# Graph attention kernel: what runs between the three attention loops is rearranged

### What is the reference?

```python
def _gat_layer(x, src, dst, W, a_src, a_dst, b):
    h = (x @ W).reshape(N, H, C)
    alpha_s = jnp.einsum('nhc,hc->nh', h, a_src)
    alpha_d = jnp.einsum('nhc,hc->nh', h, a_dst)
    e = jax.nn.leaky_relu(alpha_s[src] + alpha_d[dst], 0.2)
    m = jax.ops.segment_max(e, dst, num_segments=N)
    m = jnp.where(jnp.isfinite(m), m, 0.0)
    ex = jnp.exp(e - m[dst])
    den = jax.ops.segment_sum(ex, dst, num_segments=N)
    alpha = ex / (den[dst] + 1e-16)
    msg = h[src] * alpha[:, :, None]
    out = jax.ops.segment_sum(msg, dst, num_segments=N)
    return out.reshape(N, H * C) + b
for l in range(3):
    x = jax.nn.relu(_gat_layer(x, src, dst, W[l], att_src[l], att_dst[l], bias[l]))
```

### Which lines change?

- The weights, attention vectors and biases of all three layers are loaded at the start of the kernel (48 small transfers) and their products with the attention vectors made there (`w_all`). A layer copies its own out with VectorE.
- The maxima over the partitions are taken by a TensorE transpose, a VectorE reduction and a matmul with a diagonal, in place of GpSimd's all-reduce.
- `u_row` was made by a Relu with bias, a cap and an exponential with scale 0.8; now it is one exponential of the matmul's result with scale and bias, and a clip between 1 and `E_TOP` by VectorE.
- `gain`, `knee` and the scaled features are made while the parts of `u_row` are; the scaled features go to a tile of their own (`h_gain`) in place of `h_sb`.
- The sums are copied, turned, divided, turned back and put through Relu in 8 groups of 1 to 4 blocks, the first two turned before the last step's matmuls; the matmuls of the last step are followed group by group.
- The loops over the 8 parts of `u_row` are unrolled.

```diff
+    PIECES = [(0, at, min(4, GB[0] - at), 4 + at // 4) for at in range(0, GB[0], 4)] +              [(1, GB[0] + q * GB[1] // GQ, GB[1] // GQ, q) for q in range(GQ)]
+    NP = len(PIECES)
...
             sp.wait_ge(s_turns, 1)
+            for l in range(LAYERS):
+                for h in range(HEADS):
+                    rows = slice(HS * h, HS * h + DH)
+                    sp.dma_start(heads(w_all[rows, l, 0:P])[:, :, 0:DH], heads(gat_w[l, DH * h:DH * h + DH, :])).then_inc(s_lw, 16)
+                    sp.dma_start(att_all[rows, l, h:h + 1], att_src[l, h:h + 1, :].rearrange("h c -> c h")).then_inc(s_lw, 16)
...
             with sp.Fori(0, LAYERS) as l:
-                sp.wait_ge(s_b2e, len(G4))
-                sp.wait_ge(s_layer, l + 1)
-                for h in range(HEADS):
...
             with pool.Fori(0, LAYERS) as l:
-                pool.wait_ge(s_ext, l + 1)
-                stand(pool)
-                nc.gpsimd.partition_all_reduce(extremes[:], extreme[:], P, RMAX).then_inc(s_ar, 1)
...
             with pe.Fori(0, LAYERS) as l:
-                pe.wait_ge(s_layer, l + 1)
-                pe.wait_ge(s_lw, (l + 1) * 16 * 4 * HEADS)
-                nc.tensor.transpose(psP[:, 0, 0:P], w_gat[:], ident[:]).then_inc(s_lp, 1)
...
+                pe.wait_ge(s_cat, l + 1)
+
+                ready = GQ
+                pe.wait_ge(s_feat, l * NP + ready)
...
-                with pe.Fori(0, NU) as i:
+                for i in range(NU):
                     for h in range(HEADS):
                         pe.wait_ge(s_adre, (l * NU + i) * HEADS + h + 1)
-                        nc.tensor.matmul(psS[:, h, 0:GW], wad[:, h, :], featT[:, bass.ds(i * GW, GW)],
+                        nc.tensor.matmul(psS[:, h, 0:GW], wad[:, h, :], featT[:, i * GW:(i + 1) * GW],
                                          start=True, stop=True).then_inc(s_adr, 1)
+                    if i == 0:
+
+                        pe.wait_ge(s_ext, l + 1)
+                        nc.tensor.transpose(acc[0:2 * HEADS + 1, 7, 0:P], extreme[:], ident[:]).then_inc(s_peak, 1)
+                        pe.wait_ge(s_diag, l + 1)
+                        nc.tensor.matmul(acc[:, 4, 0:2 * HEADS + 1], ones[0:2 * HEADS + 1, :], diag[0:2 * HEADS + 1, :],
+                                         start=True, stop=True).then_inc(s_peak, 1)
...
+                        if n == END:
+
+                            pe.wait_ge(s_chosen, (f * len(GAT_STEPS) + n) * SIDE)
+                            pe.wait_ge(s_side, f * len(GAT_STEPS) + n)
+                            to_targets(0)
+                            to_targets(1)
...
+                    for q in range(GQ):
+                        to_features(q)
+                        to_targets(GQ + q)
+                    for q in range(GQ):
+                        to_features(GQ + q)
...
                 def bend(i):
                     for h in range(HEADS):
                         act.wait_ge(s_adr, (l * NU + i) * HEADS + h + 1)
-                        nc.scalar.activation(u_row[:, h, bass.ds(i * GW, GW)], psS[:, h, 0:GW], ACT.Relu, bias=extremes[:, h:h + 1]
+                        nc.scalar.activation(u_row[:, h, i * GW:(i + 1) * GW], psS[:, h, 0:GW], ACT.Exp, scale=0.8, bias=lift8[:, h:h + 1]
                                              ).then_inc(s_adre, 1)
 
-                def grow(i):
-                    act.wait_ge(s_cap, l * NU + i + 1)
-                    u = u_row[:, :, bass.ds(i * GW, GW)]
-                    nc.scalar.activation(u, u, ACT.Exp, scale=0.8).then_inc(s_u, 1)
...
+                for i in range(NU):
+                    dve.wait_ge(s_adre, (l * NU + i + 1) * HEADS + HEADS)
+                    u = u_row[:, :, i * GW:(i + 1) * GW]
+                    nc.vector.tensor_scalar(u, u, 1.0, E_TOP, ALU.max, ALU.min).then_inc(s_u, 1)
...
-                    dve.wait_ge(s_turned, f + 1)
-                    sums = turned_sums.rearrange("p b (h c) -> p b h c", h=HEADS)
-                    link_fast(nc.vector.tensor_scalar(rden[:], sums[:, :, :, DH], 1e-30, None, ALU.max))
...
+                    for j, (_, at, k, to) in enumerate(PIECES):
+                        dve.wait_ge(s_turned, f * NP + j + 1)
+                        sums = acc[:, to, 0:k * P].rearrange("p (b h c) -> p b h c", b=k, h=HEADS)
+                        r = rden[:, at:at + k, :]
+                        nc.vector.tensor_scalar(r, sums[:, :, :, DH], 1e-30, None, ALU.max).then_inc(s_own, 1)
+                        dve.wait_ge(s_own, 2 * (f * NP + j) + 1)
+                        nc.vector.reciprocal(r, r).then_inc(s_own, 1)
+                        dve.wait_ge(s_own, 2 * (f * NP + j) + 2)
+                        nc.vector.tensor_tensor(wide(h_gain[:, at:at + k, :]), sums[:, :, :, 0:DH],
+                                                r.unsqueeze(3).to_broadcast([P, k, HEADS, DH]), ALU.mult).then_inc(s_quot, 1)
```

More of the change, by code:

```diff
@@ L23 @@
 E_HI = 22026.465794806718
+E_TOP = 7.016735912097631e20
 def build(nc, x, src, dst, q_w, k_w, v_w, gat_w, att_src, att_dst, gat_b, out):
@@ L118, in build @@
         square = outT[:, 0:NB * D].rearrange("p (b f) -> p b f", f=D)
-        w_gat = sb("w_gat", [P, P], F32)
         w_gatT = sb("w_gatT", [P, P], F32)
-        att_blk = sb("att_blk", [P, 2 * HEADS], F32)
+        w_all = sb("w_all", [P, LAYERS, HC], F32)
+        att_all = sb("att_all", [P, LAYERS, 2 * HEADS], F32)
+        bias_all = sb("bias_all", [P, LAYERS], F32)
         bias = sb("bias", [P, 1], F32)
+        peak = sb("peak", [P, 1], F32)
+        diag = sb("diag", [P, 2 * HEADS + 1], F32)
+        lift8 = sb("lift8", [P, HEADS], F32)
         eps = sb("eps", [P, 1], F32)
@@ L287, in build @@
         s_lpe = sem("s_lpe")
+        s_cat = sem("s_cat")
         s_wad = sem("s_wad")
+        s_peak = sem("s_peak")
+        s_diag = sem("s_diag")
+        s_sums = sem("s_sums")
+        s_tail = sem("s_tail")
+        s_turned = sem("s_turned")
+        s_back = sem("s_back")
+        s_quot = sem("s_quot")
         s_ad = sem("s_ad")
@@ L299, in build @@
         s_relu = sem("s_relu")
-        s_layer = sem("s_layer")
+        s_feat = sem("s_feat")
         s_f = sem("s_f")
@@ L313, in build @@
         s_gain = sem("s_gain")
-        s_cap = sem("s_cap")
         s_u = sem("s_u")
@@ L336, in build, with pieces_for @@
         zero32 = zero16[:].bitcast(F32)
+        def pieces_for(b):
+            return next(j + 1 for j, (_, at, k, _) in enumerate(PIECES) if at + k > b)
         def heads(ap):
@@ L388, in _ @@
             sp.wait_ge(s_turns, 1)
+            for l in range(LAYERS):
[3 more added lines that the diff above has]
+                    sp.dma_start(att_all[rows, l, h:h + 1], att_src[l, h:h + 1, :].rearrange("h c -> c h")).then_inc(s_lw, 16)
+                    sp.dma_start(att_all[rows, l, HEADS + h:HEADS + h + 1], att_dst[l, h:h + 1, :].rearrange("h c -> c h")).then_inc(s_lw, 16)
+                    sp.dma_start(bias_all[rows, l:l + 1], gat_b[l:l + 1, DH * h:DH * h + DH].rearrange("l c -> c l")).then_inc(s_lw, 16)
             sp.dma_start(snaps[:, WH, :], zero16[:].bitcast(F32)[:, 0:P]).then_inc(s_zrow, 16)
@@ L594, in _ @@
                 last.then_inc(s_pm, 1)
+                m += 1
+            pe.wait_ge(s_lw, 16 * 4 * HEADS * LAYERS)
+            for l in range(LAYERS):
+                nc.tensor.transpose(bank(m)[:, 0:P], w_all[:, l, 0:P], ident[:]).then_inc(s_pm, 1)
+                m += 1
+                pe.wait_ge(s_pe, m)
+                nc.tensor.matmul(bank(m)[:, 0:2 * HEADS], w_gatT[:], att_all[:, l, :], start=True, stop=True).then_inc(s_pm, 1)
                 m += 1
@@ L760, in _ @@
             with pe.Fori(0, LAYERS) as l:
-                pe.wait_ge(s_layer, l + 1)
-                pe.wait_ge(s_lw, (l + 1) * 16 * 4 * HEADS)
-                nc.tensor.transpose(psP[:, 0, 0:P], w_gat[:], ident[:]).then_inc(s_lp, 1)
-                pe.wait_ge(s_lpe, l * LPREP + 1)
-                nc.tensor.matmul(psP[:, 1, 0:2 * HEADS], w_gatT[:], att_blk[:], start=True, stop=True).then_inc(s_lp, 1)
-                pe.wait_ge(s_lpe, l * LPREP + 2)
+                pe.wait_ge(s_cat, l + 1)
+                ready = GQ
+                pe.wait_ge(s_feat, l * NP + ready)
                 for m, g, k in G3:
                     if m >= 2:
-                        pe.wait_ge(s_lpe, l * LPREP + 2 + 2 * (m - 1))
+                        pe.wait_ge(s_lpe, l * LPREP + 2 * (m - 1))
                     for b in range(k):
+                        if pieces_for(g + b) > ready:
+                            ready = pieces_for(g + b)
+                            pe.wait_ge(s_feat, l * NP + ready)
                         last = nc.tensor.matmul(psP[:, m % 2, b * HC:(b + 1) * HC], featT[:, (g + b) * P:(g + b + 1) * P],
@@ L833, in _, with add, to_targets, to_features @@
                     turn(1, *GAT_STEPS[1])
+                    pe.wait_ge(s_gain, l + 1)
+                    stand(pe)
+                    def add(n, q, h):
```

(123 more changed lines are left out.)

61 lines of the change are left out of this document (13 added, 48 removed).

### What did one profiled run look like?

How to read it: one execution, slowest core, us unless ns; L and a number is a source line. 1 busy time by engine, 2 the same in 40 slices (tenths; PEclk the granted TensorE clock), 3 DMA queues, 4 the chain that set the end, 5 groups by cost and what they waited for, 6 DMA issues and landing times.

```text
span 2327.5 us, 46498 instructions
## 1 busy us (share of the span) xinstructions
PE 1643.2 (71%) x16530; PEld 982.0 (42%) x16530; DVE 1975.3 (85%) x1656; ACT 1576.9 (68%) x2163; POOL 608.2 (26%) x297
## 2 busy tenths in 40 slices
PE   2432578888899999999956666765566765666663
PEld 1322258888555555555533222324222333323332
DVE  9788589999799999999971899981799991699995
ACT  1110058888687888788845788874888882888882
POOL 1000000000111111111100465650365660265551
PEclk7655789999899999999978799997899997799998
DMA  1000036655566666666610222210122210122220
GB/s 38 1 0 0 0 133 241 239 234 236 146 113 102 111 104 112 101 111 102 115 23 23 67 82 70 76 42 24 53 82 71 76 55 11 52 81 72 75 69 21
DMA packets 220497, 195.65 MB, mean 84 GB/s; under 512 B 103494, under 2 KB 184518, under 8 KB 220352
## 3 DMA queue, kind: packets, MB, share of 16 engines
q1 hardware_dynamic: 138352, 173.13, 23.2%
q0 software_dynamic: 82000, 20.49, 9.2%
HBM read 104.69 MB, written 88.85 MB: 83 GB/s over the span
## 4 chain that ended last, share of the span: by engine, by line
DVE 56%; issue 19%; PE 18%; ACT 3%; SPq 1%; DVEq 1%; DMA 0%; POOL 0%; ACTq 0%; POOLq 0%
DVE chosen L1419 24%; DVE wts L1253 6%; DVE hot L1213 6%; PE acc L682 6%; DVE key L1125 4%; DVE wts L1248 4%; DVE key L1126 3%; DVE cnt L1242 3%; PE acc L781 2%; PE acc L844 2%; PE acc L608 2%; PE acc L772 1%; PE acc L690 1%; ACT u_row L978 1%; PE acc L718 1%
## 5 line engine op out<-in xcount | busy, mean ns | idle before, releaser
L1419 DVE SCALAR_TENSOR_TENSOR chosen<-u_row,knee,acc 128x1664 f32<-128x1664 f32 (+1 forms) x450 | 807.5, 1875 | 19.4 <-ACT c_side L1042 15.4
L562 POOL TENSOR_TENSOR chosen<-chosen,c_side 128x1664 f32<-128x1664 f32 (+1 forms) x150 | 486.4, 3243 | 444.1 <-ACT chosen L1049 444.1
L844 PE MATMUL acc<-chosen,v_sb 128*32 128x384 f32 (+1 forms) x4800 | 450.0, 517 | 14.0 <-DVE chosen L1419 12.2
L535 POOL DMA_DIRECT2D counts<-cnt x125 | 110.7, 886 | 1062.7 <-DVE cnt L1242 803.6
L829 PE MATMUL acc<-ident,c 128*128 128x128 bf16 x1875 | 138.2, 227 | 275.0 <-DVE chosen L1419 245.5
L1046 ACT ACTIVATE chosen<-u_row,neg_knee 128x1664 f32<-128x1664 f32 (+1 forms) x150 | 244.4, 1629 | 100.2 <-PE acc L844 100.2
L1213 DVE TENSOR_TENSOR hot<-stair,vals 128x4096 bf16<-128x4096 bf16 x128 | 281.9, 2274 | 0.5 <-DVE hot L1204 0.5
L682 PE MATMUL acc<-hot 128*128 128x128 bf16 x4096 | 251.7, 220 | 32.1 <-DVE hot L1213 32.0
L829 PEld LDWEIGHTS acc<-ident,c 128*128 128x128 bf16 x1875 | 112.1, 102 | 379.4 <-DVE chosen L1419 346.7
L690 PE MATMUL acc<-qk_all 32*128 32x512 f32 x2000 | 248.9, 471 | 7.9 <-ACT wts L939 2.9
L682 PEld LDWEIGHTS acc<-hot 128*128 128x128 bf16 x4096 | 230.6, 98 | 53.3 <-ACT held L930 50.4
(11 more groups left out here) (195 smaller groups left out, 1674.7 us busy)
## 6 DMA issues: line engine op xcount, KB each, us to landing
snaps<-held SPq DMA_DIRECT2D x128, 512.0 KB, 3.3
r_in<-snaps SPq DMA_DIRECT2D x626, 64.0 KB, 2.1
c<-counts SPq DMA_DIRECT2D x75, 416.0 KB, 3.2
c<-counts SPq DMA_DIRECT2D x75, 384.0 KB, 3.1
counts<-cnt POOLq DMA_DIRECT2D x125, 160.0 KB, 3.5
out_dram<-chosen SPq DMA_DIRECT2D x1, 1152.0 KB
edge<-in_src_dram SPq DMA_DIRECT2D x1, 390.6 KB
edge<-in_dst_dram SPq DMA_DIRECT2D x1, 390.6 KB
```

Source lines behind the costliest of these rows:

```text
L562: nc.gpsimd.tensor_tensor(out_w, out_w, c_side[:, n % 2, 0:w], ALU.mult).then_inc(s_pooled, 1)
L844: last = nc.tensor.matmul(acc[HS * h:HS * h + HS, q, 0:w], h_sb[:, b, HS * h:HS * h + HS], chosen[:, (n * HEADS + h) % WS, q * w:(q + 1) * w],
L1419: nc.vector.scalar_tensor_tensor(chosen[:, (n * HEADS + h) % WS, 0:w], u_row[:, h, GFROM[c] * P:GFROM[c] * P + w], knee[:, b, h:h + 1], ps ...
```

### What were the times without the change?

| | before |
|---|---|
| median of three runs | 2331.65 us |
| profiled execution | 2329.14 us, span 2327.5 us |
| busy: PE / DVE / ACT / POOL | 1643.2 / 1975.3 / 1576.9 / 608.2 us |
| share of the chain that ended last | DVE 56%, issue 19%, PE 18%, ACT 3% |
| mean granted TensorE clock | 0.904 |

### What happened to the run time?

Run time went down by 4.5%.

The changed kernel takes 2225.72 us (median of 4 runs, 2224.50 to 2226.78) against 2331.48 for the kernel before: a ratio of 0.9545, 95% interval 0.9533 to 0.9557, 105.8 us less. The forecast was 2214 us with a range of 2196 to 2238. The profiled spans, one execution each, are 2222.9 and 2327.5 us, 104.6 apart.

A forecast was written before the change was run, and what follows sets the result against it. No engine bounds the stretches between GAT loops; their stages run serially. Savings of 40 us counted twice, 29 in the first layer and 10 at the end total about 119 us, giving 2214 us, range 2196 to 2238.

The forecast's parts named there:

- The account by stages: Between two GAT loops: stages run one after another, so shortening each saves its piece, 40 us in sum.
- Division in groups: After a loop: division and turning of the sums, 19.5 us, falls to 9.5 by overlapping the last matmuls, 10 saved.
- Weight load: Before the projection: the load and two small matmuls take 12.9 us; only a short copy remains, 12 saved.
- such losses in unrolled code: Unrolled layer body: code fetch stalls, with early transfers delaying the sort, cost over 120 us, about 2345 us; slower, chance 0.02.
- Projection: Projection in each layer: stays at 9 us, a microsecond less if TensorE has not idled before it.
- Extremes: From projection to end of all-reduce, some 7 us: small TensorE and VectorE steps take 2.5 after the reductions, 4 saved.
- Target row: Parts of the target row, 27 us: without the second exponential TensorE bounds them, about 22, 5 to 7 saved.
- From the row to the first weights: Last stage before a loop: factors and scaling move ahead; register loads, one turn and one copy remain, 5 us, 6 saved.
- Early loads free: Kernel start: 48 loads cost SP some 29 us of issue while VectorE sorts, before TensorE is needed, so nothing.

### Why was the prediction right, and where it was too high?

The kernel became 105.8 us faster (2331.5 to 2225.7 us). The stages of one stretch between two loops were forecast to save 40 us, all the stretches between, ahead of and behind the loops 119, and the time 2214 us; it lies in the range of 2196 to 2238. The account by stages was right, two things outside of it were not: what the engines do at the turn of the layer loop, and what a wait does to TensorE's clock.

**Main cause.** Between the three loops of the graph attention (GAT) layers nearly everything is one serial chain, and the change takes pieces out of it. The gaps between loops fell from 87.7 to 52.0 us, the gap before the first loop from 73.1 to 46.0, and the end from 44.8 to 35.6: 107.7 us in all, while the loops stayed at 817 us. With one part put back at a time the kernel slowed by 34.3 us for the weight loads in each layer (2260.1 us), 28.2 for the target row in three steps (2253.9), 17.7 for the maxima by GpSimd (2243.4), 17.4 for the division in one group (2243.1) and 5.8 for the scaling behind the row (2231.5). The largest single part is the weight loads. That is 103.4 together, but that it comes so near the whole is partly luck: the parts touch one another, the times hold some microseconds from outside of the gaps, and in the gaps alone the five add up to 97.5 of the 107.7 us.

**Division in groups, 10 us a gap forecast: right.** The stage went from 19.7 to 9.7 us.

**Weight load, 12 us forecast, 9.9 measured: the step that failed.** The forecast took it that only a short copy would remain. But VectorE, ScalarE and TensorE go back to the top of a long layer body there and stand 2.6 to 3.6 us before their first instruction. In the kernel before this could pass under the 12.9 us of loading; with the load gone it is on the path. With the three layers written out the stand disappeared, and the gap fell from 52.0 to 46.7 us. The first layer of the changed kernel, entered from above, has no such stand (its stage of weights takes 1.1 us). The forecast had looked for such losses in unrolled code, and they were in the loop that stayed. The DMA queues for instructions moved eight packets in the 15 us around the stand (1538 to 1553), seven of them from 1547 on, and one in the same 15 us of the kernel with the layers written out. That the stand is the time in which instructions are fetched again is argued from this and not shown: writing the layers out also removes the loop's jump and counter. The Trainium skill, page "Advanced Engine Details and Errata", section "ISA Cache", says that a sequencer keeps two lines of 256 instructions (more on TensorE). The packets and the run with written-out layers agree with a fetch of what is no longer held; no run here shows the size of the cache.

**Projection, 1 us forecast, 0.3 measured.** The forecast made this microsecond hang on a condition, that TensorE has not idled before the projection, and then counted it in full. TensorE had idled, 3.6 us at the loop turn, and the projection ran at a mean granted clock of 0.74. With the layers written out it ran at 1.00 and took 6.4 us in place of 8.8, so the condition was right and worth 2.4 us. The loop turn cost 3.0 us itself and 3.1 in the stage of the projection; the gap became only 5.3 us shorter without it, as the target row then took 1.6 us longer, with its first 16 matmuls at a clock of 0.76.

**Where the missing microseconds lie.** By the profiled spans 104.5 of the forecast 119 us came. Of the other 14.5, 4.3 lie in each gap between two GAT loops (2.1 weights, 0.7 projection, 1.1 from the row to the first weights, 0.4 the rest), 2.7 in the first gap and the end, 0.7 in the loops, and 2.5 ahead of all of them, where the profiled runs of like kernels differ by up to 4.9 us anyway.

**Extremes, 4 us forecast: right in the stage (7.3 to 3.5 us), too small in effect.** The forecast read some 7 us for this stage; the chain from which it read shows 8.0 from the projection's last matmul to the end of the all-reduce, and the windows 7.3. With the maxima by GpSimd put back each later gap grew by 6.1 us: 3.8 for the stage, and 2.3 for the target row behind it, as TensorE came back from the wait at half clock (0.50, 1.2 GHz). The forecast counted this slow start as the target row's. The Trainium skill, page "TensorE: Matmul & The Clock Gate", section "HAM oscillation — how this bites in real kernels", describes this pattern for waits on a DMA, short bursts of matmuls with waits between them that each start cold; this trace agrees for a wait on GpSimd, with 1.00 before the wait and 0.50 behind it.

**Target row, 5 to 7 us forecast: right in size, 6.8 (27.3 to 20.5), and in part by luck.** With the maxima by GpSimd put back the row's 56 matmuls took 21.4 us in place of 19.1, so 2.3 of the 6.8 come from the clock and belong to the extremes, which leaves 4.5 for the single exponential. TensorE sets the pace of the row now, 2.69 us for 8 matmuls. That the scaling could go under the row depends on the single exponential: with Relu, cap and exponential put back, ScalarE waited 3.6 us for the cap behind the scaling on VectorE, and the row took 29.9 us.

**From the row to the first weights, 6 us forecast, 4.9 measured.** With the scaling out of the way TensorE still stands 2.84 us before the first turn, where its code has three register loads and a branch. So the early scaling is worth only 1.9 us a gap.

**Early loads free: right.** The 48 transfers at the start were issued from 13.9 to 40.8 us, 27 us where 29 were forecast, and TensorE's last product of them ended near 46 us, ahead of the sort's first matmul at 57.6 (57.2 before).

### What carries over to other kernels?

A long wait in a serial stretch hides whatever else happens under it, here the turn of the loop and the fall of TensorE's clock; before counting the whole wait as gain, ask what each engine does in it. Where a loop body is long and its top is on the path, write the few turns out and compare. Price an idle TensorE with the first matmuls behind it, and credit that price to whatever made it wait.

### What did the runs show of the hardware that was not expected?

At the top of a long loop body VectorE stood 2.56 us, ScalarE 2.99 and TensorE 3.61 before the first instruction; with the body written out three times, none of this was left, and each of the two gaps was 5.3 us shorter. VectorE's part is hidden by a long last instruction: from the start of its last instruction to the first of the next layer passed 3.0 us, whether that last one took 0.46 us or 2.66. An all-reduce of GpSimd on 9 columns is recorded with 0.43 us of work, but 5.6 us pass before it. A projection of 50 matmuls took 8.75 us after 3.6 us of idle TensorE (mean granted clock 0.74) and 6.37 without it (1.00).
